# Reordered first loads, first norms, chunk 0 and branch hints, with one norm applied by GpSimd, in a two-batch FFN, attention, FFN kernel on eight cores

### Which function is being tuned?

```python
# x: 16 x 512 x 256 f32; HIDDEN = 768; integer FFN weights in -127..127
def layernorm(x): return (x - mean(x)) / sqrt(var(x) + 1e-5)          # no scale, no bias
def ffn(x, wg, wu, wd):                                               # weights times 1/127
    h = silu(x @ wg.T) * (x @ wu.T)
    return h @ wd.T
def attn(x):
    q, k, v = x @ wq.T + bq, x @ wk.T + bk, x @ wv.T + bv
    q, k = rope(q), rope(k)
    return softmax(q @ k.T / sqrt(256)) @ v
x = x + 0.5 * ffn(layernorm(x))
x = x + attn(layernorm(x))
x = x + 0.5 * ffn(layernorm(x))
```

### What does the change do?

- Loads: both halves of batch 0's `x` go first, then the first two weight chunks, and the halves of batch 1's `x` stand between the weight chunks instead of behind them.
- ScalarE's `norm_hi 0` steps stand after one weight conversion instead of after four; the later conversions stand between the tanh and hidden steps. `norm 1 0` stands ahead of chunk 2 instead of behind it.
- Chunk 0 does the gate and up products with the high part of each half of the tokens first, and all products with the low part after them.
- Norm 1 is normalised by GpSimd (`tensor_scalar`, subtract then multiply, on 128x256) in place of VectorE.
- The warm-up transposes are 28 ahead of norm 0 0 and 4 ahead of norm 0 1, in place of 22 ahead of everything.
- The conditional second run becomes an explicit branch with a hint placed before the first run, on every engine but SyncE.

```diff
 PLAN (TensorE)
-    norm 0 0, norm 0 1, chunk 0, chunk 1, chunk 2, norm 1 0, chunk 3, chunk 4, norm 1 1, chunk 5, chunk 6, down 0 0,
+    warm 28, norm 0 0, warm 4, norm 0 1, chunk 0, chunk 1, norm 1 0, chunk 2, chunk 3, chunk 4, norm 1 1, chunk 5, chunk 6, down 0 0,
 STEPS scalar
-    gate_up_weight_hi 0, gate_up_weight_hi 1, gate_up_weight_hi 2, gate_up_weight_hi 3, norm_hi 0 0, norm_hi 0 1,
-    tanh 0, gate_up_weight_hi 4, tanh 1, hidden_hi 0, gate_up_weight_hi 5, down_weight_hi 0, tanh 2,
-    down_weight_hi 1, qkv_weight_hi 0, tanh 3, hidden_hi 1, down_weight_hi 2, tanh 4, norm_hi 1 0, hidden_hi 2,
+    gate_up_weight_hi 0, norm_hi 0 0, norm_hi 0 1, gate_up_weight_hi 1, tanh 0, gate_up_weight_hi 2, tanh 1,
+    hidden_hi 0, gate_up_weight_hi 3, norm_hi 1 0, tanh 2, hidden_hi 1, gate_up_weight_hi 4, tanh 3, hidden_hi 2,
+    gate_up_weight_hi 5, down_weight_hi 0, tanh 4, down_weight_hi 1, qkv_weight_hi 0, down_weight_hi 2,
     hidden_hi 3, norm_hi 1 1, tanh 5, hidden_hi 4, weight_check 0, hidden_hi 5, tanh 6, weight_check 1,
 STEPS vector
-    statistics 1 0, silu 0, hidden 0, normalise_early 1 0, silu 1, statistics 1 1, hidden 1, silu 2, hidden 2,
-    silu 3, normalise_early 1 1, hidden 3, silu 4, norm_lo 1 0, hidden 4, norm_lo 1 1, silu 5, hidden 5, silu 6,
+    statistics 1 0, silu 0, hidden 0, silu 1, hidden 1, statistics 1 1, silu 2, hidden 2,
+    norm_lo 1 0, silu 3, hidden 3, silu 4, hidden 4, norm_lo 1 1, silu 5, hidden 5, silu 6,
 STEPS gpsimd
-    inverse_std 0 0, inverse_std 0 1, inverse_std 1 0, inverse_std 1 1, hidden_lo 0, hidden_lo 1, hidden_lo 2,
+    inverse_std 0 0, inverse_std 0 1, inverse_std 1 0, normalise 1 0, hidden_lo 0, inverse_std 1 1, normalise 1 1, hidden_lo 1, hidden_lo 2,

-NORMALISED_BY_VECTOR = [0, 1, 3]
-WARM_UPS = 22
+NORMALISED_BY_VECTOR, NORMALISED_BY_GPSIMD = [0, 3], [1]
+WITHOUT_SHIFT = sorted(NORMALISED_BY_VECTOR + NORMALISED_BY_GPSIMD)

-        def both_runs(eng, program):
+        def both_runs(eng, name, program):
+            at_start = eng.mark_branch_hint_location()
             program(0)
             eng.wait_ge(out_taken, OUTS[("flag",)] + 1)
             wide = eng.value_load(wide_flag[0:1, 0:1], min_val=0, max_val=1)
-            with eng.If(wide > 0):
+            eng.br_lt(wide, 1, on_true=f"{name}_done", on_false=f"{name}_general").branch_hint(at_start)
+            with nc.body(f"{name}_general"):
                 eng.wait_ge(stored, 16 * len(STORES))
                 program(1)
+            nc.switch_bb(f"{name}_done")

             def load_all():
                 load_x(0, 0)
+                load_x(0, 1)
                 load_gate_up(0)
-                load_x(0, 1)
-                for h in range(1, CHUNKS):
-                    load_gate_up(h)
+                load_gate_up(1)
                 load_x(1, 0)
+                load_gate_up(2)
+                load_gate_up(3)
                 load_x(1, 1)
+                load_gate_up(4)
+                load_gate_up(5)
                 sp.dma_start(down_int, w_down).then_inc(down_loaded, 16)

+                def normalise(n, half):                       # GpSimd
+                    k = 2 * n + half
+                    wait(rstd_ready, k + 1, HALF_NORMS)
+                    wait(turned, TURNS["norm", n - 1, half] + 1, len(TURNS))
+                    for u in range(HALF_TILES):
+                        nc.gpsimd.tensor_scalar(xn[:, half, u], resid[:, n % BATCHES, HALF_TILES * half + u], mean_var[:, half, u, 0:1],
+                                                rstd[:, half, u:u + 1], ALU.subtract, ALU.mult).then_inc((first_tile_normed, normed)[u], 1)

 chunk(m): both sides of a half are now done before the next half, the low part behind
+                    for halves in parts:
+                        tokens = tokens_of(halves)
+                        for w, ps, ready, taken in sides:
...
+                            if h == 0 and w == GATE:
+                                wait(turned_hi, TURNS["norm", n, halves[-1]] + 1, len(TURNS))
+                            products(ps[m % 2][:, tokens], with_hi(h, w, n, tokens), last=False)
+                            if m > 0:
+                                with_lo(m, w, ps, ready, halves)
+                        if m == 0:
+                            for w, ps, ready, taken in sides:
+                                with_lo(m, w, ps, ready, halves)
```

More of the change, by code:

```diff
@@ L393, in inverse_std @@
                     nc.gpsimd.tensor_tensor(rstd[:, half], var_eps[:, half], minus_half[:], ALU.pow).then_inc(rstd_ready, 1)
-                    if n in NORMALISED_BY_VECTOR:
+                    if n in WITHOUT_SHIFT:
                         return
-                    early = 2 * sum(e < n for e in NORMALISED_BY_VECTOR)
-                    wait(negated, HALF_TILES * (k - early + 1), HALF_TILES * (HALF_NORMS - 2 * len(NORMALISED_BY_VECTOR)))
+                    early = 2 * sum(e < n for e in WITHOUT_SHIFT)
+                    wait(negated, HALF_TILES * (k - early + 1), HALF_TILES * (HALF_NORMS - 2 * len(WITHOUT_SHIFT)))
                     wait(rstd_ready, k + 1, HALF_NORMS)
                     nc.gpsimd.tensor_tensor(shift[:, half], minus_mean[:, half], rstd[:, half], ALU.mult).then_inc(shift_ready, 1)
+                def normalise(n, half):
[5 more added lines that the diff above has]
+                                                rstd[:, half, u:u + 1], ALU.subtract, ALU.mult).then_inc((first_tile_normed, normed)[u], 1)
                 def hidden_lo(m):
@@ L426, in value_bias @@
                     last.then_inc(v_bias_added, 1)
-                does = {"qkv_weight_lo": qkv_weight_lo, "inverse_std": inverse_std, "hidden_lo": hidden_lo, "rotate": rotate, "query_lo": query_lo,
+                does = {"qkv_weight_lo": qkv_weight_lo, "inverse_std": inverse_std, "normalise": normalise, "hidden_lo": hidden_lo, "rotate": rotate, "query_lo": query_lo,
                         "value_bias": value_bias}
@@ L434, in _ @@
             make_constants()
-            both_runs(pool, program)
+            both_runs(pool, "gpsimd", program)
         @block.scalar
@@ L456, in normalise @@
                     k = 2 * n + half
-                    early = 2 * sum(e < n for e in NORMALISED_BY_VECTOR)
-                    wait(shift_ready, k - early + 1, HALF_NORMS - 2 * len(NORMALISED_BY_VECTOR))
+                    early = 2 * sum(e < n for e in WITHOUT_SHIFT)
+                    wait(shift_ready, k - early + 1, HALF_NORMS - 2 * len(WITHOUT_SHIFT))
                     if n > 0:
@@ L542, in program @@
                         does[kind](*at)
-            both_runs(act, program)
+            both_runs(act, "scalar", program)
         @block.vector
@@ L694, in program @@
                         does[kind](*at)
-            both_runs(dve, program)
+            both_runs(dve, "vector", program)
         @block.tensor
@@ L728, in norm_turn, with with_hi, with_lo @@
                     last.then_inc(turned, 1)
+                def with_hi(h, w, n, tokens):
+                    return [(part[:, h, w, c], xt_hi[n % 3][:, c, tokens])
+                            for c in range(DC) for part in (gate_up_hi, gate_up_lo)[:ffn_passes - 1]]
+                def with_lo(m, w, ps, ready, halves):
+                    stream, h = stream_of(m), hidden_of(m)
+                    n, tokens = NORM_OF_STREAM[stream], tokens_of(halves)
+                    if h == 0 and w == GATE:
+                        wait(turned_lo, TURNS["norm", n, halves[-1]] + 1, len(TURNS))
+                    last = products(ps[m % 2][:, tokens], [(gate_up_hi[:, h, w, c], xt_lo[n % 3][:, c, tokens]) for c in range(DC)], first=False)
+                    if halves[-1] == halves_of(m)[-1]:
+                        last.then_inc(ready, 1)
                 def chunk(m):
@@ L736, in chunk @@
                         pe.wait_ge(gate_up_ready, h + 1)
[L737 to L751, removed]
+                    sides = ((GATE, gate_ps, gate_ready, silu_ready), (UP, up_ps, up_ready, hid_ready))
@@ new lines, in chunk @@
+                    for halves in parts:
+                        tokens = tokens_of(halves)
+                        for w, ps, ready, taken in sides:
+                            if halves == parts[0]:
+                                reuse(taken, m - 1, CHUNK_STEPS)
+                                if m == 2 * CHUNKS + 1:
+                                    wait(qk_taken, 4 * BATCHES, 4 * BATCHES)
+                                if h < 2:
+                                    reuse(out_taken, earlier_in_bank(("chunk", m), f"{('gate', 'up')[w]}{m % 2}", OUTS), len(OUTS))
@@ L864, in flag, with warm @@
                     nc.tensor.matmul(out_ps[0:1, 0:1], too_large_any[:], ones[:], start=True, stop=True).then_inc(out_ready, 1)
+                def warm(count):
+                    for _ in range(count if run == 0 else 0):
+                        nc.tensor.transpose(gate_ps[1][:, 0:P], ident[:], ident[:])
```

(6 more changed lines are left out.)

### Where does the old version spend its time?

How to read it: one execution, slowest core, us unless ns; L and a number is a source line. 1 busy time by engine, 2 the same in 40 slices (tenths; PEclk the granted TensorE clock), 3 DMA queues, 4 the chain that set the end, 5 groups by cost and what they waited for, 6 DMA issues and landing times.

```text
span 139.2 us, 2280 instructions; the slowest of 8 cores (135.7 to 139.2 us)
## 1 busy us (share of the span) xinstructions
PE 126.0 (91%) x784; PEld 110.9 (80%) x784; DVE 99.0 (71%) x249; ACT 70.3 (51%) x139; POOL 67.1 (48%) x77
## 2 busy tenths in 40 slices
PE   5535999998999999999999889999999999999970
PEld 5523988768888889977888769888898999999970
DVE  0373678966788796798889597759788648888530
ACT  3134378989459903415553146536735631887300
POOL 2220107685979985971522726731329301367510
PEclk9965599999999999999999999999999999999997
DMA  3799940000000000000000000000000000300022
GB/s 110 162 275 359 320 168 0 0 7 0 0 0 2 0 5 0 0 0 0 5 0 2 0 2 0 5 0 0 0 0 0 0 5 0 151 0 7 0 82 82
DMA packets 3183, 6.09 MB, mean 44 GB/s; under 512 B 608, under 2 KB 992, under 8 KB 3168
## 3 DMA queue, kind: packets, MB, share of 16 engines
q1 hardware_dynamic: 3168, 5.90, 13.4%
HBM read 4.85 MB, written 1.05 MB: 42 GB/s over the span
## 4 chain that ended last, share of the span: by engine, by line


## 5 line engine op out<-in xcount | busy, mean ns | idle before, releaser
L405 POOL TENSOR_TENSOR hid_lo<-hid,hid_hi 128x512 fp32r<-128x512 f32 (+1 forms) x30 | 31.7, 1072 | 20.8 <-ACT hid_hi L487 20.8
L393 POOL TENSOR_TENSOR rstd<-var_eps,minus_half 128x2 f32<-128x2 f32 x12 | 9.4, 785 | 35.0 <-DVE var_eps L577 35.0
L478 ACT ACTIVATE gated<-gate_ps 128x512 f32<-128x512 f32 (+1 forms) x30 | 15.3, 509 | 15.0 <-PE gate_ps L703 14.8
L607 DVE SCALAR_TENSOR_TENSOR gated<-gated,gate_ps 128x512 f32<-128x512 f32 (+1 forms) x30 | 17.3, 577 | 7.2 <-ACT gated L478 6.8
L703 PE MATMUL gate_ps<-xt_hi,gate_up_hi 128*128 128x512 f32 (+1 forms) x62 | 17.9, 372 | 1.6 <-ACT xt_hi L470 1.6
L616 DVE TENSOR_TENSOR hid<-gated,up_ps 128x512 f32<-128x512 f32 (+1 forms) x30 | 17.4, 578 | 1.1 <-PE up_ps L703 0.5
L703 PE MATMUL gate_ps<-xt_lo,gate_up_hi 128*128 128x512 f32 (+1 forms) x62 | 17.3, 362 | 0.2 <-DVE xt_lo L600 0.2
L703 PE MATMUL up_ps<-xt_hi,gate_up_hi 128*128 128x512 f32 (+1 forms) x62 | 16.7, 352 | 0.0
L703 PE MATMUL up_ps<-xt_lo,gate_up_hi 128*128 128x512 f32 (+1 forms) x62 | 16.7, 351 | 0.0
L487 ACT ACTIVATE hid_hi<-hid 128x512 fp32r<-128x512 f32 (+1 forms) x30 | 15.9, 541 | 1.3 <-DVE hid L616 1.1
L571 DVE BATCH_NORM_STATS2 bn<-resid 128x6 f32<-128x256 f32 x24 | 9.0, 417 | 6.6 <-DMA resid<-x 6.4
(11 more groups left out here) (130 smaller groups left out, 330.0 us busy)
## 6 DMA issues: line engine op xcount, KB each, us to landing
gate_up_int<-gate_up SPq DMA_DIRECT2D x6, 256.0 KB, 7.8
resid<-x SPq DMA_DIRECT2D x4, 256.0 KB, 6.9
turned_qk<-down SPq DMA_DIRECT2D x1, 768.0 KB, 9.7
cross<-qkv SPq DMA_DIRECT2D x2, 256.0 KB, 10.0
rope_sb<-rope SPq DMA_DIRECT2D x1, 512.0 KB, 9.3
out<-resid SPq DMA_DIRECT2D x1, 512.0 KB, 2.7
prob<-qkv SPq DMA_DIRECT2D x1, 256.0 KB, 10.3
out<-resid SPq DMA_DIRECT2D x1, 256.0 KB, 2.7
```

Source lines behind the costliest of these rows:

```text
L393: nc.gpsimd.tensor_tensor(rstd[:, half], var_eps[:, half], minus_half[:], ALU.pow).then_inc(rstd_ready, 1)
L405: nc.gpsimd.tensor_tensor(hid_tile(hid_lo, m), hid[:, m % 3, tokens], hid_tile(hid_hi, m).bitcast(F32), ALU.subtract).then_inc(hid_lo_read ...
L478: nc.scalar.activation(gated[:, m % 2, tokens], gate_ps[m % 2][:, tokens], ACT.Tanh, scale=0.5 * WEIGHT_SCALE).then_inc(tanh_ready, 1)
L607: nc.vector.scalar_tensor_tensor(gated[:, m % 2, tokens], gated[:, m % 2, tokens], 1.0, gate_ps[m % 2][:, tokens], ALU.add, ALU.mult).then ...
```

### How fast was the old version?

| | before |
|---|---|
| median of 3 runs | 140.73 us (140.38 to 140.75) |
| the profiled execution's own time | 141.03 us |
| its span, slowest core (core 7) | 139.2 us |
| its spans, all cores | 135.7 to 139.2 us |
| TensorE busy | 126.0 us, 91% of the span |
| VectorE busy | 99.0 us, 71% |
| ScalarE busy | 70.3 us, 51% |
| GpSimd busy | 67.1 us, 48% |

### Faster or slower?

New time over old: 0.9765, so faster.

The changed kernel takes 137.19 us (median of 4 runs, 136.97 to 137.59) against 140.56 us of the kernel before in the same comparison. The ratio is 0.9765, 95% interval 0.9735 to 0.9795: 2.35% faster, 3.4 us. The profiled execution's own time is 136.97 us, its span 135.2 us; that of before was 141.03 and 139.2 us.

A forecast was written before the change was run, and what follows sets the result against it. TensorE is nearly always busy from about 32 us, so the gain lies before that, where TensorE waits. The down stage moves forward 4 to 4.7 us; 140.7 less 4.3 is 136.4 us, range 134.6 to 138.9.

The forecast's parts named there:

- The second half of x lands near 4.9 us, chunk 0 starts near 9: Kernel start: x's second half, loaded second, lands near 4.9 instead of 7.55 us; chunk 0 starts about 3.8 us earlier.
- Chunk 0 then runs at full clock, worth up to 1.5 us, of which not all arrives: Chunk 0 on TensorE: transposes follow the longer warm-up with little gap, so clock 0.50 may become full, saving 1.5 us.
- The down stage moves forward by 4 to 4.7 us on the slowest core: Before down 0 0: ScalarE's steps added from 8 us put the last hidden_hi at 25.2 to 26 us, not 29.86.
- Sum: 140.7 less 4.3: Whole kernel: everything behind the down stage keeps its order and length, so 4.3 us come off, giving 136.4 us.
- Branch hints count as nothing: Kernel end: the hints count as nothing, since the last store ends the kernel.
- The move of norm 1 to GpSimd relieves the busier engine: Norm 1: moving two normalise steps off VectorE, busy 9.29 of 10 us between 20 and 30 us, relieves it.
- The way to a slower kernel that the forecast named: Norm 1 0 ahead of chunk 2: slow GpSimd, TensorE waiting, half clock, later weight chunks; 141.5 us; chance of slower 0.04.

### Why the prediction came out right, and where it was off

Forecast were 136.4 us, in a range of 134.6 to 138.9; measured were 137.19.

The main cause of the 3.4 us is that the first real chunk (chunk 0) starts earlier, 8.63 instead of 11.47 us in the mean of the cores and 9.14 instead of 12.78 on the slowest one. The stretch from there to the down stage gives 0.2 us more in the mean (18.80 instead of 19.02), and everything from the down stage to the last add keeps its length, 102.86 against 102.87 us.

That earlier start needs two parts of the change together. In the kernel before, ScalarE released chunk 0 on every core: its fourth weight conversion waited for a late load (until 11.52 us on the slowest core), and the copy of the transposed input stood behind it. With only these four conversions of the changed kernel put back ahead of the copies, the kernel took 1.0009 of the time before: the whole gain was gone, though x was early. With only the second half of x put back behind the first weight chunk, it took 0.9930. The changed kernel takes 0.9765. The order of products within chunk 0, the earlier norm 1 0 and the earlier loads of batch 1's x were not taken back alone, so what they give or cost isn't known.

- **The second half of x lands near 4.9 us, chunk 0 starts near 9.** The times came out right: VectorE starts on that half at 4.96 us, chunk 0 at 9.14 us on the core that the forecast was worked out for. The wait that ends last is another one, which the forecast put at nothing. It followed only x, through normalising and transposing, and TensorE was free of that at 8.46 us. But the first weight chunk was now loaded third instead of second and converted at 7.88 instead of 4.86 us, ahead of the copies, and TensorE waited 0.68 us for it. That this fell within the forecast's rounding is luck: in a second profile of the changed kernel the same wait was 1.86 us on one core, whose chunk 0 started at 9.67 us. On other cores the half is taken up by 5.77 us at the latest, where it was 7.55 before.
- **Chunk 0 then runs at full clock, worth up to 1.5 us, of which not all arrives.** The clock came as forecast: PEclk is 1.00 where it was 0.50, that is 2.4 instead of 1.2 GHz. Of its worth little arrived. On the kernel before, extra warm-up transposes alone brought 139.44 against 141.06 us, and the stretch from chunk 0 to the down stage shrank from 19.02 to 17.45 us. In the changed kernel that stretch is 18.80 us (on the slowest core 18.55 instead of 19.47): nearly all of the clock's worth is taken by other waits. One is 0.98 us for GpSimd's normalise, and from 22 to 30 us ScalarE is busy 7.97 of 8.00 us. With the conversions put back, two cores at 0.50 from 14 to 16 us and two at 1.00 throughout took the same 18.55 us for it. How the clock moves is seen on the slowest core of that variant: TensorE idles 5.21 us, the granted clock goes from 1.00 over 0.81 to 0.50, and only in the stretch from 18 to 20 us, while chunk 1 runs, does it read 0.98 again. The Trainium skill (TensorE: Matmul & The Clock Gate, Part 1) has the same two states, half rate after idling and full rate after sustained work; the traces agree, with 0.50 and 1.00 in the rows.
- **The down stage moves forward by 4 to 4.7 us on the slowest core, since ScalarE's steps from 8 us on set its time.** Right: 4.56 us, and ScalarE is busy nearly without a gap there.
- **"Sum: 140.7 less 4.3".** This is the term that was mis-sized: measured were 3.4 us. The forecast took what one core of one execution gained for what the median of the slowest cores gains. On that core the last add came 4.55 us earlier. Of this, 0.55 us went into the tail behind the last add, 4.67 instead of 4.12 us (in it SyncE waited 2.0 instead of 1.1 us for the last stores to land), which leaves 4.0 us between the two spans and 4.06 between the two profiled times. The rest is which execution was profiled: 141.03 us lies 0.47 above the median of before, 136.97 lies 0.22 below that of after, and 4.06 less 0.69 is 3.37, the measured difference. The cores used to differ at the last add by 3.5 us (131.6 to 135.1), so the one with the latest load set the time, whatever its tail. Now they differ by 1.0 us (129.7 to 130.7), and of eight nearly equal cores the one with a long tail ends last. That the tail varies from core to core is shown; that this choice, and not something else in the change, makes the slowest core's tail long is argued from the nearly equal means (4.24 before, 4.19 after).
- **Branch hints count as nothing.** Right: without them the kernel took 0.9757 of the time before, with them 0.9769 on the same chip, a difference far inside the intervals. The tails spread more with the hints (3.0 to 5.23 us) than without (3.91 to 4.91), about nearly the same mean.
- **The move of norm 1 to GpSimd relieves the busier engine.** The direction was right, the price was missed. GpSimd takes 1.22 us for a tile for which VectorE takes 0.41, and TensorE waits 0.98 us for it. The way to a slower kernel that the forecast named (slow GpSimd, TensorE waiting several microseconds, its clock falling) thus began, but the wait stayed short and the clock at 1.00. With norm 1 back on VectorE, in the places tried, the kernel took 0.9837 of the time before instead of 0.9765: VectorE's step stood ahead of the hidden product and held it, and one tile took 1365 to 1375 ns on every core while GpSimd was in a 1.29 us subtraction.

### What carries over to other kernels?

The first real work of a kernel waits for the latest of several chains (the load, the engine that copies, the conversions ahead of it), and all have to be shortened together: here the early second half of x, taken back alone, cost about two thirds of the gain, and ScalarE's order all of it. A load that is moved forward pushes another back, and that one may then be the last to arrive: a forecast should follow both. An engine with a fixed order should have no step that waits for a late load ahead of a step that the first matmul needs. When a gain is read from one core's trace and the cores spread by microseconds, the forecast should go by the spread: the time is a maximum, and once the cores are even, the part that still varies (here the tail) may decide.

### What was not expected of the hardware?

The same normalise of a 128x256 f32 tile by `tensor_scalar` took GpSimd 1220 to 1227 ns (norm 1) and VectorE 406 to 414 ns (norm 0) on the slowest core of the changed kernel, a factor of 3.0; GpSimd's own two-input `tensor_tensor` on 128x256 takes less, 738 ns. The Trainium skill (GPSIMD Engine Reference, Engine selection) states that GpSimd is about 2 times slower for two-input elementwise work and roughly at line rate with one input. The trace doesn't agree with the latter for this operation with its two per-partition operands, and the measurement decides.

VectorE's normalise can also be held by GpSimd. In the kernel before, one of the tiles of norm 1 1 took 1407 ns, and 1402 to 1414 ns on the eight cores; its window (23.5 to 26 us, core 7) and GpSimd's row there:

```profile
L594 DVE TENSOR_SCALAR xn<-resid,mean_var,rstd x2: 400/904/1407, 23.8 to 25.1; 128x256 f32<-128x256 f32 x2
```

```profile
23.75 1.30 POOL L405 TENSOR_TENSOR hid_lo<-hid,hid_hi 128x512 fp32r<-128x512 f32 x1 [0.94 <-ACT hid_hi L487]
```

The held tile, 23.79 to 25.19 us, ends just after GpSimd's subtraction (25.05), as it did with norm 1 put back on VectorE. The Trainium skill (SBUF — State Buffer, SBUF: two separate sides) calls the port pair that VectorE and GpSimd share an exclusive lock, held for a whole instruction. The two traces agree with that: about 1.0 us of waiting for a 0.4 us operation. VectorE's normalise of norm 0, when GpSimd was in no such operation (at most raising 128x2 values to a power), took 406 to 414 ns.

The tail behind the last add varied from 3.0 to 5.2 us over the cores of the profiles with hints, while the 102.9 us ahead of it never varied by more than 0.15 us. Much of what varies is how long SyncE waits for the last stores to land. Waits of the changed kernel (total us, times, longest), core 7 with a tail of 4.67 us and core 4 with 3.18:

```profile
SPq L370 <- DMA out<-resid: 2.0, 1, 2.0
...
SPq L370 <- DMA out<-resid: 0.7, 1, 0.7
```

Why these stores of the same size land sooner on one core than on another stays open.
